# First unit's x and convolution in two parts, and loads moved behind the first B and C rows

## What was changed

For unit 0, `l` and `m` make columns 0 to 255 of x and of the convolution once tiles 0 and 1 are normalised; `x` and `c` of unit 0 then make columns 256 to 511. The loads of tile 4 wait for the row numbers of tile 3. Tiles 5 and 6 are loaded ahead of the first B row as before; tile 7, the eight pieces of tiles 8 and 9, the z weights, the output weights, the bias and the stores of the first tokens are issued among the loads of steps 0 to 9. The search of tile 7 moves into step 0, the gather of tile 7 behind step 1's product, and the moments, normalisation and transposes of tiles 5 to 7 move with them. Tiles 8 and 9 are searched in steps 3 and 5, where it was 1 and 4. The slots for early tiles no longer share memory with the first `hb` buffer. The diff, with the part left out in which ScalarE takes `l`, `m`, `x` and `c` with the same bounds of columns:

```diff
@@ -54,8 +54,16 @@
 STEPS = {0: [("x0", 1), ("x1", 1)], 1: [("x2", 1), ("x3", 1)], 2: [("c0", 1)], 3: [("c1", 1)], 4: [("c2", 1)], 5: [("c3", 1)],
          7: [("proj", 1)], 8: [("d0", 1), ("d1", 1)], 13: [("d2", 1), ("d3", 1)]}
 
-FIRST_STEPS = {0: [("n", 4), ("n", 5)], 1: [("n", 6), ("n", 7)], 2: [("x0", 1), ("x1", 1)], 3: [("x2", 1), ("x3", 1)], 4: [("c0", 1)],
-               5: [("c1", 1), ("c2", 1)], 6: [("c3", 1)], 7: [("proj", 1)], 8: [("d0", 1), ("d1", 1)], 13: [("d2", 1), ("d3", 1)]}
+FIRST_STEPS = {0: [("n", 4), ("n", 5), ("f", 7)], 2: [("n", 6)], 3: [("n", 7), ("x0", 1), ("x1", 1)], 4: [("x2", 1), ("x3", 1)],
+               5: [("c0", 1), ("c1", 1)], 6: [("c2", 1), ("c3", 1)], 7: [("proj", 1)], 8: [("d0", 1), ("d1", 1)],
+               13: [("d2", 1), ("d3", 1)]}
+
+LOW = 2 * P
+LATE_TILE = 7
+GATHER_LATE_AT = 1
+MOMENTS_FIRST = {0: 6, 1: 7}
+NORM_FIRST = {1: 6, 2: 7}
+STORE_FIRST_X = {3: range(0, TC), 6: range(TC, EARLY_TILES)}
 MAKE = (2, 0, 9, 0)
 
 GRAB = (0, 0, 1, 9)
...
@@ -194,9 +202,10 @@
         self.again = again
         first = (block_products("x", 0) + block_products("c", 0) + [("proj", 0)] + block_products("d", 0))
         if not again:
-            first = ([("f", 0), ("f", 1), ("f", 2), ("n", 0), ("f", 3), ("n", 1), ("n", 2), ("n", 3), ("x0", 0), ("x1", 0),
-                      ("f", 4), ("x2", 0), ("x3", 0), ("f", 5), ("c0", 0), ("f", 6), ("c1", 0), ("c2", 0), ("f", 7), ("c3", 0),
-                      ("proj", 0)] + block_products("d", 0))
+            first = ([("f", 0), ("f", 1), ("f", 2), ("n", 0), ("n", 1)] + block_products("l", 0) + [
+                     ("f", 3), ("m0", 0), ("m1", 0), ("n", 2), ("m2", 0), ("m3", 0), ("n", 3), ("x0", 0), ("x1", 0), ("f", 4),
+                     ("x2", 0), ("x3", 0), ("c0", 0), ("c1", 0), ("f", 5), ("c2", 0), ("c3", 0), ("proj", 0),
+                     ("d0", 0), ("d1", 0), ("f", 6), ("d2", 0), ("d3", 0)])
         self.first = first
         self.products = first + [p for n in range(UNITS) for s in range(STEPS_PER_UNIT) for p in self.step(n, s)]
         self.index = {p: i for i, p in enumerate(self.products)}
@@ -283,7 +292,7 @@
         self.eye_words = c.take(EYE_RING * PIECE * P)
         hb_words = c.take(RING * KI * T)
         self.hb = [hb_words[:, i * KI * T:(i + 1) * KI * T].rearrange("p (k n) -> p k n", k=KI) for i in range(RING)]
-        early = Carve(hb_words)
+        early = Carve(hb_words[:, KI * T:])
         pieces = [self.eye_words[:, i * PIECE * P:(i + 1) * PIECE * P] for i in range(EYE_RING)]
         self.eye = pieces + [early.take(PIECE * P) for _ in range(EARLY_RING - EYE_RING)]
         self.x_tok = c.take(X_RING * DIM).rearrange("p (i n) -> p i n", i=X_RING)
@@ -563,6 +572,12 @@
     def delta(n, j):
         return delta_half(n, j // KH)[:, j % KH]
 
+    def columns(kind, n):
+
+        if kind[0] in "lm":
+            return 0, LOW
+        return (LOW if kind[0] in "xc" and n == 0 and not again else 0), T
+
     def state_of(g, b):
         n, s = divmod(g, STEPS_PER_UNIT)
         half, pair = divmod(s, PAIRS)
@@ -638,22 +653,14 @@
             for p in range(2 * PIECES, 3 * PIECES):
                 load_early(sp, p)
             weights.load_x(sp, t, 0)
-            for p in range(3 * PIECES, 5 * PIECES):
+            for p in range(3 * PIECES, 4 * PIECES):
+                load_early(sp, p)
+            sp.wait_ge(rows_ready, rows_done(TC - 1))
+            for p in range(4 * PIECES, 5 * PIECES):
                 load_early(sp, p)
             weights.load_projections(sp, t, 0)
-            for p in range(5 * PIECES, EARLY_TILES * PIECES):
+            for p in range(5 * PIECES, LATE_TILE * PIECES):
                 load_early(sp, p)
-            for j in range(PIECES):
-                load_piece(sp, j)
-            weights.load_z(sp, t, 0)
-            for d in range(DIRS):
-                sp.dma_start(lay.op_t[d], t["out_proj"][d]).then_inc(fold_ld, 16)
-                sp.dma_start(lay.cw_t[d], t["conv_w"][d]).then_inc(fold_ld, 16)
-            for j in range(PIECES, EYE_RING):
-                load_piece(sp, j)
-            for i in range(TC):
-                store_x(i)
-            sp.dma_start(lay.bias, t["bias"].to_broadcast([P, DIM])).then_inc(bias_ld, 16)
         else:
             weights.load_x(sp, t, 0)
             weights.load_projections(sp, t, 0)
@@ -679,16 +686,30 @@
                          .to_broadcast([P, 2 * T])).then_inc(c_ld[g % C_RING], 16)
 
 
+        load_b(0)
+        load_c(0)
+        load_b(1)
         for g in range(UNITS * STEPS_PER_UNIT):
-            load_b(g)
-            if g:
+            if g >= 2:
+                load_b(g)
                 load_c(g - 1)
             if not again:
+                if g == 0:
+                    for p in range(LATE_TILE * PIECES, EARLY_TILES * PIECES):
+                        load_early(sp, p)
+                if g in (1, 2):
+                    for j in range(PIECES * (g - 1), PIECES * g):
+                        load_piece(sp, j)
+                if g in (4, 5):
+                    sp.dma_start(lay.op_t[g - 4], t["out_proj"][g - 4]).then_inc(fold_ld, 16)
+                    sp.dma_start(lay.cw_t[g - 4], t["conv_w"][g - 4]).then_inc(fold_ld, 16)
+                if g == 9:
+                    weights.load_z(sp, t, 0)
+                    sp.dma_start(lay.bias, t["bias"].to_broadcast([P, DIM])).then_inc(bias_ld, 16)
                 for j in RELOAD_AT.get(g, ()):
                     load_piece(sp, j)
-                if g == 2:
-                    for i in range(TC, EARLY_TILES):
-                        store_x(i)
+                for i in STORE_FIRST_X.get(g, ()):
+                    store_x(i)
                 if g in STORE_X_AT:
                     store_x(STORE_X_AT[g])
@@ -766,8 +787,12 @@
                 pe.wait_ge(taken, took("y", n))
                 for k in range(KI):
                     m = nc.tensor.matmul(bank[:, 0:DIM], lay.y_turned[:, k], lay.w_out[0][:, k], start=(k == 0), stop=(k == KI - 1))
-            elif kind[0] == "x":
+            elif kind[0] in "xl":
                 j = int(kind[1])
+                lo, hi = columns(kind, n)
+                if kind == "l0":
+                    pe.wait_ge(taken, took("n", LOW // P - 1))
+                    pe.wait_ge(weights.x_ld, 16)
                 if kind == "x0":
                     if from_scratch(n):
                         loads = n // 2 + 1 if again else (n - NCH) // 2 + 1
@@ -778,18 +803,19 @@
                         pe.wait_ge(weights.x_ld, 16 * (n // NCH + 1))
                 col = j * P
                 for k in range(KD):
-                    moving = x_in[n % 2][:, k] if n < NCH else x_in[n % 2][:, k, ::-1]
-                    m = nc.tensor.matmul(bank, lay.w_in[:, k, col:col + P], moving, start=(k == 0), stop=(k == KD - 1))
-            elif kind[0] == "c":
+                    moving = x_in[n % 2][:, k, lo:hi] if n < NCH else x_in[n % 2][:, k, ::-1]
+                    m = nc.tensor.matmul(bank[:, 0:hi - lo], lay.w_in[:, k, col:col + P], moving, start=(k == 0), stop=(k == KD - 1))
+            elif kind[0] in "cm":
                 j = int(kind[1])
-                if kind == "c0":
+                lo, hi = columns(kind, n)
+                if kind in ("c0", "m0"):
                     pe.wait_ge(diag_ready, n // NCH + 1)
                     pe.wait_ge(pad_clear, n // NCH + 1)
                 if n % NCH:
                     pe.wait_ge(carried, n - n // NCH)
-                pe.wait_ge(taken, took("x" + str(j), n))
+                pe.wait_ge(taken, took(("x" if kind[0] == "c" else "l") + str(j), n))
                 for a in range(TAPS):
-                    m = nc.tensor.matmul(bank, lay.conv_diag[:, j, a], x_pre[:, j, a:a + T],
+                    m = nc.tensor.matmul(bank[:, 0:hi - lo], lay.conv_diag[:, j, a], x_pre[:, j, a + lo:a + hi],
                                          start=(a == 0), stop=(a == TAPS - 1))
             elif kind == "proj":
                 pe.wait_ge(silu_x_done, n + 1)
...
@@ -1078,25 +1106,34 @@
             taps_on_diagonals(0)
             take("f", 2)
             act.wait_ge(gb_ld, 16)
-            normalise(0)
-            take("n", 0)
-            take("f", 3)
-            for i in range(1, TC):
+            for i in range(LOW // P):
                 normalise(i)
                 take("n", i)
-                after("n", i)
-            for p in plan.first[plan.first.index(("x0", 0)):plan.first.index(("proj", 0))]:
+            for p in plan.first[plan.first.index(("l0", 0)):plan.first.index(("n", 2))]:
                 take(*p)
+            normalise(2)
+            take("n", 2)
+            take("m2", 0)
+            take("m3", 0)
+            normalise(3)
+            take("n", 3)
+            after("n", 3)
+            for p in plan.first[plan.first.index(("x0", 0)):plan.first.index(("c0", 0))]:
+                take(*p)
+            take("c0", 0)
+            take("c1", 0)
```

(36 more changed lines are left out.)

## What the kernel has to compute

```python
x1 = einsum('ij,bcj->bci', spiral_eye, x1).transpose(0, 2, 1)
x2 = flip(x1, axis=1)
# for each of m1 (on x1) and m2 (on x2), after layernorm:
x, z = split(u @ in_proj)
x = silu(conv_b + sum(xp[:, k:k + ls, :] * conv_w[:, k] for k in range(4)))
dt, Bs, Cs = split(x @ x_proj)
delta = softplus(dt @ dt_w + dt_b)
def step(h, inp):
    dA = exp(dtt[:, :, None] * A)
    h = h * dA + (dtt * xt)[:, :, None] * Bt[:, None, :]
    return (h, einsum('bds,bs->bd', h, Ct))
y = (ys + x * D) * silu(z) @ out_proj
# despiral_eye on m1's y, despiral_r_eye on m2's y, concatenate, then conv_w and conv_b
```

## Baseline

| what | value |
|---|---|
| time, median of 3 runs | 1905.55 us (1903.18 to 1908.16) |
| profiled execution, span of the slowest core | 1896.8 us (all cores: 1879.4 to 1896.8) |
| POOL, DVE, ACT, PE busy | 91%, 90%, 77%, 71% |
| granted TensorE clock, by core | 0.810 to 0.835 |
| DMA | 463.22 MB, mean 244 GB/s |
| chain that ended last | POOL 31%, DMA 25%, issue 16%, DVE 12% |
| last piece of tile 3 found (first instruction behind it) | 41.11 us |
| SiLU of unit 0's x issued (with its table load) | 82.63 us |
| first B row issued | 94.19 us |
| first scan on DVE starts | 105.35 us |
| u times B of steps 3, 11 and 16 starts (POOL) | 117.90, 178.59, 215.44 us |

### Its profile

How to read it: one execution, slowest core, us unless ns; L and a number is a source line. 1 busy time by engine, 2 the same in 40 slices (tenths; PEclk the granted TensorE clock), 3 DMA queues, 4 the chain that set the end, 5 groups by cost and what they waited for, 6 DMA issues and landing times.

```text
span 1896.8 us, 25032 instructions; the slowest of 8 cores (1879.4 to 1896.8 us)
## 1 busy us (share of the span) xinstructions
PE 1341.7 (71%) x7554; PEld 928.7 (49%) x7554; DVE 1705.3 (90%) x1891; ACT 1451.8 (77%) x3194; POOL 1734.1 (91%) x671
## 2 busy tenths in 40 slices
PE   1777786868678695866868686766868676776565
PEld 1345555546455564544555454544455454445354
DVE  0089899999999999989999999999999999999984
ACT  3577887878778777787888878888888878787753
POOL 0088999999999999999999999999999999999994
PEclk9978887978778786777879898878889888888798
DMA  9978988877898998878888888888888888886652
GB/s 259 295 224 248 279 253 256 262 250 235 266 269 238 259 240 228 264 231 265 256 255 254 244 253 263 244 262 258 249 250 237 254 248 270 247 267 208 177 174 80
DMA packets 149888, 463.22 MB, mean 244 GB/s; under 512 B 19920, under 2 KB 41680, under 8 KB 149744
## 3 DMA queue, kind: packets, MB, share of 16 engines
q1 hardware_dynamic: 141072, 444.59, 78.5%
q0 software_dynamic: 5120, 10.52, 1.8%
q10 hardware_dynamic: 3552, 6.42, 1.0%
HBM read 434.20 MB, written 27.26 MB: 243 GB/s over the span
## 4 chain that ended last, share of the span: by engine, by line
POOL 31%; DMA 25%; issue 16%; DVE 12%; PE 8%; ACT 6%; SPq 1%; POOLq 0%; DVEq 0%; ACTq 0%
DMA arena<-bc_scr 23%; POOL arena L1269 23%; DVE da_ps L1334 6%; POOL arena L1199 6%; DVE arena L1340 4%; ACT da_ps L1133 2%; PE g_ps L792 2%; PE y_ps L816 2%; PE g_ps L803 1%; DVE arena L1334 1%; DMA arena<-spiral_dram 1%; PE g_ps L782 1%; SPq L594 1%; DVE arena L1313 1%; POOL arena L1208 1%
## 5 line engine op out<-in xcount | busy, mean ns | idle before, releaser
L1269 POOL TENSOR_TENSOR arena<-arena 128x2048 f32<-128x2048 f32 x256 | 1159.6, 4530 | 24.9 <-issue 22.3
L1334 DVE TENSOR_TENSOR_SCAN da_ps<-da_ps,arena 128x512 f32<-128x512 f32 x708 | 880.1, 1274 | 58.4 <-ACT da_ps L1133 46.0
L1133 ACT ACTIVATE da_ps<-arena 128x512 f32<-128x512 f32 x1024 | 684.3, 684 | 17.1 <-ACT arena L948 0.4
L816 PE MATMUL y_ps<-arena 128*128 128x128 f32 x4096 | 591.8, 308 | 44.4 <-POOL arena L1199 42.9
L816 PEld LDWEIGHTS y_ps<-arena 128*128 128x128 f32 x4096 | 550.2, 161 | 147.8 <-issue 68.3
L1340 DVE TENSOR_TENSOR arena<-da_ps,arena 128x512 f32<-128x512 f32 x708 | 454.8, 672 | 8.2 <-DMA arena<-bc_scr 8.1
L1199 POOL TENSOR_TENSOR arena<-arena 128x512 f32<-128x512 f32 (+1 forms) x256 | 390.9, 1527 | 7.3 <-ACT arena L1006 6.1
L1334 DVE TENSOR_TENSOR_SCAN arena<-da_ps,arena 128x512 f32<-128x512 f32 x316 | 393.6, 1261 | 0.6 <-ACT da_ps L1133 0.6
L792 PE MATMUL g_ps<-arena 128*128 128x512 f32 x512 | 237.8, 608 | 11.3 <-ACT arena L931 11.3
L1006 ACT ACTIVATE arena<-da_ps 128x2 f32<-128x2 f32 (+1 forms) x452 | 75.7, 167 | 217.6 <-DVE arena L1340 213.6
L983 ACT ACTIVATE arena<-arena 128x1024 f32<-128x1024 f32 x192 | 200.6, 1045 | 0.9 <-issue 0.9
(11 more groups left out here) (97 smaller groups left out, 1052.4 us busy)
## 6 DMA issues: line engine op xcount, KB each, us to landing
arena<-bc_scr SPq DMA_DIRECT2D x512, 512.0 KB, 6.5
arena<-spiral_dram SPq DMA_DIRECT2D x216, 512.0 KB, 9.6
arena<-despiral_dram SPq DMA_DIRECT2D x64, 512.0 KB, 7.4
y_scr<-arena SPq DMA_DIRECT2D x32, 512.0 KB, 9.5
xt_scr<-arena ACTq DMA_DIRECT2D x8, 512.0 KB, 8.3
xn_scr<-arena SPq DMA_DIRECT2D x32, 128.0 KB, 9.8
arena<-xt_scr SPq DMA_DIRECT2D x8, 512.0 KB, 8.6
arena<-in_proj_dram SPq DMA_DIRECT2D x2, 512.0 KB, 18.6
```

What stands on the lines that cost most here:

```text
L816: m = nc.tensor.matmul(sums_at(q, b % KH), hb[g % RING][:, b, q * P:(q + 1) * P], ident, is_transpose=True, start=False, stop=last, skip_g ...
L1133: nc.scalar.activation(da_ps[:, b], delta(n, k), ACT.Exp, scale=a_neg[n // NCH][:, k, st:st + 1]).then_inc(da_ready, 1)
L1269: nc.gpsimd.tensor_tensor(hb[g % RING].rearrange("p (s k) t -> p s k t", s=2), both, rows_b, ALU.mult).then_inc(bu_ready, 1)
L1334: nc.vector.tensor_tensor_scan(h, da_ps[:, b], hb[g % RING][:, b], where[:, st, k:k + 1], ALU.mult, ALU.add).then_inc(scanned, 1)
```

## Timing with the edit

The kernel now needs 0.82% more time.

| | before | after |
|---|---|---|
| time, median of 13 runs each | 1908.16 us (1901.45 to 1917.61) | 1921.28 us (1916.39 to 1931.83) |
| ratio after / before | | 1.0082, 95% interval 1.0065 to 1.0100 |
| profiled execution, span of its slowest core | 1896.8 us | 1919.2 us |
| first u times B starts, median of 8 cores | 100.2 us | 98.8 us |
| u times B of step 3 | 117.6 us | 128.1 us |

The kernel became slower by 0.82% (0.0082 times 1908.16 is 15.6 us). The ratio is formed from fast runs alone, without the one of 1931.83 us, in which one die ran at a lower granted clock (0.73); the two medians, over all runs, give 1.0069. The lower rows are read off GpSimd's timeline of every core. The first step begins 1.4 us earlier; by step 6 the kernel is 21.0 us behind, and it stays there: 20.9 us at step 16 and 20.2 us at step 64. The loss lies in the first six steps and is never made up.

The account below looks back on a forecast made before the run. Ahead of the first scan, a serial chain of tile 3's arrival, gather, x products and convolutions was taken as the bound. 14 us earlier start less 10 us returned gives 4 us gained: 1901.5 us, range 1892 to 1911 us.

Parts of the forecast that it names:

- The halved x and convolution take 11.8 us off the chain: Ahead of the first scan: columns 0 to 255 made while tiles 2 and 3 arrive, about half of 23.6 us leaves.
- The gather of tile 3 meets an emptier queue, 4 us off its 7.89 us: Ahead of the first scan: tile 4 is held until tile 3's rows are known, so this gather shortens by 4 us.
- ScalarE waits some 2 us for tile 4's gather: Before the last two convolutions: a cost of some 2 us set against the gains on the chain.
- The first step starts about 14 us earlier: Start of the first scan step: the net gain claimed from the shortened chain, about 14 us.
- 26 us of transfer, of which the slack takes 16 and 10 us come back: First ten steps: about 8.3 MB behind the first B and C rows; 10 us return as longer early steps.
- The late gathers of tiles 6 and 7 stay within that: Early steps: these late gathers were claimed to add nothing beyond the 10 us that come back.
- The way to the other side: First B row to step 11: DMA is the limit, 20 us return for 14 gained, 1911.5 us; slower had chance 0.19.
- 5.6 idle us: First B row to step 11: the only idle time said to absorb the moved bytes if DMA is the limit.

## Looking back

### Why the prediction was wrong

The prediction was 1901.5 us, 4 us faster, in a range of 1892 to 1911 us. Measured were 1921.28 us against 1908.16 us, a ratio of 1.0082 (1.0065 to 1.0100), about 15.6 us slower.

**Main cause.** Two costs in the first six steps, which took 61.4 us where they had taken 39.0 us (u times B of step 0 to that of step 6). First, one-hot tiles and weights moved behind the first B and C rows, out of a stretch in which the DMA engines then idled. With that deferral alone in the kernel before (6.2 of the 8.3 MB that the change moves, as tile 7 was left in place), the time rose by 0.61% (0.32 to 0.90), 11.6 us. Second, the work on tiles 5 to 8, with the stores of tiles 4 to 7, moved into steps 0 to 6 or later within them. With the deferred loads put back ahead of the first B row and tile 4 not held, this work remained, beside the harmless halves and ScalarE's new order, and the time was still 0.46% (0.21 to 0.71), 8.8 us, above before. The two sum to 20 us, the whole change to 15.6 us. Within the intervals that is no contradiction; whether they overlap was not measured.

**The halved x and convolution take 11.8 us off the chain.** Right for the stretch behind tile 3's gather, and half cancelled by a cost that was put at nothing. With the two-part x and convolution alone, the way from the landing of tile 3's tokens to the SiLU behind the convolutions took 20.4 us instead of 31.8 us (medians of the cores, here and below), 11.4 us less. But the forecast placed the first half "while tiles 2 and 3 are still on their way". In the trace of the slowest core the tokens of tiles 0 and 1 were not ready until 40.3 us, and the last piece of tile 3 had landed at 41.1 us in the kernel before. TensorE works in program order here: the four products of the first half (5.37 us in the changed kernel) stand ahead of the search of tile 3, and the gather of tile 3 was issued at 47.8 us instead of 41.6 us (48.2 us with the halves alone). So 6 us were paid ahead of the gather. With the halves alone the gather also took 10.0 instead of 7.8 us. What was left was a SiLU 2.7 us earlier, and the kernel took the same time (ratio 0.9998, 0.9974 to 1.0021).

**The gather of tile 3 meets an emptier queue, 4 us off its 7.89 us.** Right in its direction and far too large. The gather took 6.9 us in the changed kernel and 7.8 us before, 1.0 us off. Against the halves alone, where it took 10.0 us, it is 3 us. The hold on tile 4 ends with the row numbers of tile 3, the same event that lets the gather start: from 43 to 48 us the engines' share was 0.00 to 0.23 on the eight cores (0.84 to 1.01 before), and from 48 to 57 us, while the gather ran, it was 0.67 to 1.00 again. What the hold costs was left out: it left the DMA engines of the slowest core at a share of 0.48 from 40 to 60 us. With the loads put back and tile 4 still held, the B row met a full queue and the first u times B started at 109.0 us; without the hold it was 102.8 us, and 100.2 us before.

**ScalarE waits some 2 us for tile 4's gather.** Of the right kind and half its size. On the slowest core ScalarE was idle for 5.0 us until 76.11 us, as the row numbers of tile 4 came at 66.5 us and its gather took 8.62 us; the last convolution ended at 81.7 us, where it had ended at 81.8 us. Over the cores the way from tile 3's tokens to the SiLU took 24.6 us, against 20.4 us with the halves alone: 4.2 us. The SiLU came 2.1 us earlier than before (79.37 against 81.45 us). TensorE had been busy for 2.34 of the 6 us from 71 to 77 us, and its granted clock was 0.66 of full speed in the mean from 77 to 82 us and 0.50 from 86 to 90 us. In the kernel before it had been busy for all of those 6 us, and the clock was 1.00 until 86 us and 0.53 from 86 to 88 us; its two levels are 2.4 and 1.2 GHz. `proj` took 6.54 us, with 5.32 us before. The Trainium skill, "TensorE: Matmul & The Clock Gate", Part 1, has a clock with two levels that follows how busy the array has been; the traces agree.

**The first step starts about 14 us earlier.** It started 1.4 us earlier, the outcome of the three points above. The four sizes, 11.4 and 1.0 us off, 6.2 and 4.2 us on, leave the SiLU 2 us earlier. This is the first step of the prediction that failed: the sum had no term for the 6 us by which the first half's products delay the search and gather of tile 3.

**26 us of transfer, of which the slack takes 16 and 10 us come back.** The mechanism was right and its size too small: moving 6.2 of the 8.3 MB alone cost 11.6 us. By step 3 the changed kernel had lost 11.9 us against its own start. The forecast counted bytes over ten steps, but the tiles stood as nearly one block, twelve pieces of 512 KB with one B and one C row among them, ahead of rows that were needed at once: one C row took 23.00 us to land, and VectorE and GpSimd stood partly idle (busy for 6.54 and 2.38 of the 10 us from 110 to 120 us). The median landing of a row over the whole kernel is 6.7 us. The Trainium skill, "DMA: Bandwidth & Descriptors", under "Queues, rings and completion order", says that each DMA engine consumes the descriptors of a queue's ring in order; the trace agrees, as the row landed so late behind the pieces issued ahead of it. The slack was also spent: almost nothing runs on the DMA engines just ahead of the first B row any more (share 0.17 from 80 to 100 us, before 0.72). In the first 100 us 17.6 MB were moved, with 27.2 MB before.

**The late gathers of tiles 6 and 7 stay within that.** This is the step that hid the second cost. Steps 4 to 6 took 25.2 us after and 12.3 us before. With all deferred loads put back they still took 25.7 us. In them GpSimd of the slowest core waited 5.5 us for the sums of step 0, which free a buffer; on TensorE these stand behind the transposes of tile 7 and the next unit's first product, and TensorE began that product only at 141.39 us. And it waited 6.2 us for the store of tile 4's tokens ahead of the gather of tile 8. With these stores in step 3 instead of 6, steps 4 to 6 took 17.2 us. The wait of 4.5 us for the row numbers of tile 7, ahead of step 2, belongs to the first cost: it was gone on every core with the loads put back.

**The way to the other side.** It was named as DMA alone, with 20 us given back for 14 us gained, 1911.5 us. Its direction was right and its price for the early steps near (22.4 us lost between steps 0 and 6). But DMA is only part of that loss, and the 14 us gained never came. Its 5.6 idle us were also read from another stretch: they are 0.28 of 80 to 100 us, mostly ahead of the first B row. From 94 us to step 11 the share was 0.83 in the kernel before, which is 14 idle us of 84.6.

What stays open: how the second cost divides among its waits, what part of it is ScalarE's new order (with the loads back and tile 4 not held the first step starts 2.6 us late), and what moving tile 7's load costs by itself. With the store's wait removed the traces are 5 to 9 us ahead at step 16, but the timed ratios hardly moved (1.0078 for 1.0082, 1.0050 for 1.0046).

### What to carry to other kernels

Ahead of a stretch that needs the DMA engines fully, as here (share 0.83 to 1.00), idle DMA time is a loss: count the MB moved until the first step, not only the time at which it starts. A load put behind the "urgent" ones is ahead of the next urgent ones; look at the block size in the queue against how soon the next small load is needed.

Work put earlier in an in-order engine's program delays what was there. Check what the products inserted stand ahead of; here it was the search on which the longest chain of gathers hung, and 6 us lost there took back half of the 11.4 us gained behind it.

A load that is held back until the event that also starts the work it should make room for leaves the DMA engines idle ahead of that work, and then runs beside it.

Work that moves into the first steps brings its waits along: follow each semaphore (a store ahead of a gather, a transpose ahead of the sums that free a buffer) and not only its busy time.

### What the runs showed of the hardware

A gather of 128 rows, that of tile 3, took 5.6 to 8.9 us over the cores of the three kernels that held tile 4 back (median 6.9 us), and 7.8 to 10.4 us in the three with the halves that did not (medians 9.3 to 10.0 us). The chain of the slowest core alone (8.79 us with the hold, 7.89 us before) hides that.

The engines moved 327 GB/s at a share of 1.00 with one-hot tiles, near the 325 GB/s worked out ahead from 234 GB/s at 0.72. One 512 KB row took 23.00 us to land behind such tiles, where the whole kernel's median is 6.7 us.
